# A 16-head self-attention unrolled into a flat order, with Q and K projections as three products of rounded parts

**Profile.** One profiled execution on the slowest core, in us unless ns is written; L12 is line 12 of the kernel. 1 busy time (PEld: TensorE's weight loads), 2 busy tenths in 40 slices (PEclk: granted clock), 3 DMA queues, 4 the chain that ended last, 5 costly groups with the idle time before them and its releaser, 6 DMA issues.

```text
span 1253.0 us, 19439 instructions
## 1 busy us (share of the span) xinstructions
PE 1102.8 (88%) x6442; PEld 662.8 (53%) x6442; DVE 796.5 (64%) x1429; ACT 719.8 (57%) x1508; POOL 210.2 (17%) x232
## 2 busy tenths in 40 slices
PE   2699999999999999999999998668999998897996
PEld 1455555555555555577676665443344333553454
DVE  3677777777777777737656753238988975674001
ACT  1577777777777777714444442115777767664230
POOL 3000000000000000023322223331111111233112
PEclk9999999999999999999999998777999989998998
DMA  5000000000000001000100000053213021210000
GB/s 116 30 30 30 30 29 29 29 29 29 29 29 29 29 29 58 2 13 1 33 12 1 1 1 1 4 145 85 50 36 85 1 46 38 56 42 2 0 17 17
DMA packets 41580, 39.96 MB, mean 32 GB/s; under 512 B 10192, under 2 KB 28560, under 8 KB 41521
## 3 DMA queue, kind: packets, MB, share of 16 engines
q1 hardware_dynamic: 40512, 35.65, 11.0%
q0 software_dynamic: 1008, 3.53, 0.9%
HBM read 23.12 MB, written 7.66 MB: 25 GB/s over the span
## 4 chain that ended last, share of the span: by engine, by line
PE 66%; issue 13%; DVE 10%; ACT 5%; POOL 4%; SPq 1%; DMA 1%; DVEq 0%; POOLq 0%; ACTq 0%
PE out_bank L858 9%; PE score_pair L834 9%; PE pt_bank L844 7%; PE score_pair L1125 6%; PE out_bank L1074 5%; PE proj_bank L815 3%; PE pt_bank L1053 3%; PE proj_bank L819 2%; PE proj_bank L810 2%; DVE split L1454 2%; DVE nmax L1558 2%; DVE arena L1628 2%; PE score_pair L932 2%; ACT split L1270 2%; PE score_pair L1030 2%
## 5 line engine op out<-in xcount | busy, mean ns | idle before, releaser
L1558 DVE TENSOR_REDUCE nmax<-score_pair 128x2 f32<-128x1024 f32 (+1 forms) x160 | 178.9, 1133 | 40.9 <-PE score_pair L1030 23.9
L1481 DVE TENSOR_REDUCE nmax<-score_pair 128x1 f32<-128x512 f32 x256 | 171.4, 680 | 34.4 <-PE score_pair L834 31.2
L834 PE MATMUL score_pair<-k_turn,split 128*128 128x512 f32 x512 | 176.4, 437 | 6.0 <-DVE k_turn L1465 6.0
L1298 ACT ACTIVATE arena<-score_pair,nmax 128x512 f32<-128x512 f32 x256 | 174.7, 685 | 5.2 <-DVE nmax L1481 3.5
L844 PEld LDWEIGHTS pt_bank<-ident,arena 128*128 128x128 f32 x1024 | 126.9, 141 | 54.8 <-issue 32.8
L844 PE MATMUL pt_bank<-ident,arena 128*128 128x128 f32 x1024 | 153.8, 273 | 0.5 <-ACT pt_sb L1310 0.5
L1384 ACT ACTIVATE arena<-pt_bank 128x512 f32<-128x512 f32 (+1 forms) x214 | 122.4, 597 | 47.2 <-PE pt_bank L1053 20.5
L1492 DVE COPY pt_sb<-pt_bank 128x512 f32<-128x512 f32 x128 | 87.4, 683 | 54.5 <-PE pt_bank L844 54.4
L858 PE MATMUL out_bank<-pt_sb,v_sb 128*64 128x512 f32 x512 | 117.6, 599 | 0.0
L710 POOL TENSOR_TENSOR rexp<-rden,ones 128x512 f32<-128x512 f32 x32 | 33.9, 1060 | 481.1 <-DVE rden L1485 481.1
L1030 PE MATMUL score_pair<-k_turn,split 32*128 32x512 f32 x256 | 88.3, 496 | 13.9 <-issue 7.7
(11 more groups left out here) (213 smaller groups left out, 1937.1 us busy)
## 6 DMA issues: line engine op xcount, KB each, us to landing
dense<-hT SPq DMA_DIRECT2D x32, 256.0 KB, 2.3
split<-rows_q SPq DMA_DIRECT2D x96, 64.0 KB
rows_q<-dense SPq DMA_DIRECT2D x16, 256.0 KB, 2.0
k_turn<-rows_k SPq DMA_DIRECT2D x48, 64.0 KB
wq_st<-in_L_xattn_wq SPq DMA_DIRECT2D x32, 64.0 KB, 1.9
wk_st<-in_L_xattn_wk SPq DMA_DIRECT2D x32, 64.0 KB, 1.9
wv_st<-in_L_xattn_wv SPq DMA_DIRECT2D x32, 64.0 KB, 2.0
rows_k<-dense SPq DMA_DIRECT2D x8, 256.0 KB, 4.0
```

The source lines that it names most:

```text
L834: last = nc.tensor.matmul(unit_bank(ph, a, j)[:, :], q_pair[h][:, a, q * P:(q + 1) * P], kk[:, a, :], start=n == 0, stop=n == 1)
L1298: nc.scalar.activation(probs[:, a, n // QT, n % QT, :], unit_bank(ph, a, n)[:, :], ACT.Exp, bias=nmax[:, a, n:n + 1], accum_out=den[:, a, ...
L1481: nc.vector.reduce_max(nmax[:, a, n:n + 1], unit_bank(ph, a, n)[:, :], AX.X, negate=True).then_inc(ph.rowmax, 1)
L1558: nc.vector.reduce_max(dst, src, AX.X, negate=True).then_inc(top_ready, 1)
```

**Old kernel.**

- Time, median of 3: 1261.53 us
- The profiled execution: its time, its span: 1254.76 us, 1253.0 us
- Busy over the span: PE, DVE, ACT, POOL: 1102.8, 796.5, 719.8, 210.2 us
- Busy in the stretch 300 to 500 us: PE, DVE, ACT, POOL: 182.14, 152.15, 151.15, 13.79 us
- Granted TensorE clock in that stretch: 1.00
- PE in that stretch, Q projection, V projection, RB turns, by the chain: 0.87, 0.89, 0.59 us per step
- ACT: exponential of a 128 x 512 tile, copy of a turned group, copy of V, half of Q (64 x 512): 685, 585, 598, 591 ns
- DVE: copy of a turned group, reciprocals of a step: 683, 203 ns
- POOL: tensor_tensor over 128 x 512, fp32: 1060 to 1270 ns
- Start: wait for the last constants on the chain; first score product: 7.58 us; at 35.91 us

**Task.**

```python
def _attention(x, cond, wq, wk, wv, wo, bo):       # first call: cond is x
    q = (x @ wq).reshape(B, Sq, N_HEADS, D_HEAD)   # 16 heads of 64
    k = (cond @ wk).reshape(B, Sk, N_HEADS, D_HEAD)
    v = (cond @ wv).reshape(B, Sk, N_HEADS, D_HEAD)
    attn = jnp.einsum('bqhd,bkhd->bhqk', q, k) * D_HEAD ** (-0.5)
    attn = jax.nn.softmax(attn, axis=-1)
    out = jnp.einsum('bhqk,bkhd->bqhd', attn, v).reshape(B, Sq, N_HEADS * D_HEAD)
    return out @ wo + bo
h = _layernorm(x, g1, b1)
x = _attention(h, h, wq1, wk1, wv1, wo1, bo1) + x   # <- here
h = _layernorm(x, g2, b2)
x = _attention(h, cond, wq2, wk2, wv2, wo2, bo2) + x
```

**Patch.** The loop becomes one flat list of parts (`DEEP`), which each engine goes through. The number behind the @ is the lag of a part: In step s, S0@0 makes the first score tile of step s, T6@2 turns group 6 of step s - 2, and QP@-1 projects Q for step s + 1. S is a score tile, T a group of turns, PV half of the V products, QP/KP/VP the projections, QH/KH the high parts (ScalarE), QS/KS the low parts (VectorE), VC the copy of V, OC the copy of the output, R the reciprocals of two tiles and their scaling, HS and WS the splits of features and weights.

- Q and K are projected as three fp32r products each, high x high, high x low and low x high, of weights and features that are split beforehand: the weights' two parts and the features' low part on GpSimd, the features' high part on ScalarE.
- The probabilities are scaled on GpSimd ahead of the turns, two tiles after each two reciprocals. The spread of the reciprocals, its turns, its copy and the multiplication of the output are gone; ScalarE copies the output instead.
- The copies of K's high part into the padded pair are four DMAs of 128 KB a step, no longer two copies on ScalarE and two on VectorE.
- All weights are loaded once at the start; features are read in place, not staged by DMA. The first layer norm waits only for its own two columns, and the remaining constants are loaded later.

The diff, added lines of the core only (the functions that they replace stand above):

```diff
+DEEP_STEP = """S0@0 T6@2 S1@0 T7@2 R3@1 QP0@-1 S2@0 T0@1 PV1@2 QH0@-1 S3@0 QS0@-1 T1@1 KP0@-1 OC0@2
+    S4@0 R0@0 T2@1 KH0@-1 S5@0 T3@1 KS0@-1 S6@0 R1@0 WS0@-2 T4@1 VP0@0 PV0@1 S7@0 VC0@0 T5@1 R2@0"""
+DEEP_POST = "O0 O1 O2 O3 U0 O4 O5 N0 O6 Y0 O7 U1"
+def deep_order():
+    out = [("HS", 0, 0), ("WS", 0, 0), ("WS", 1, 0), ("QP", 0, 0), ("QH", 0, 0), ("QS", 0, 0), ("KP", 0, 0), ("KH", 0, 0), ("KS", 0, 0)]
+    posts = order_of(DEEP_POST)
+    for s in range(WIDE_STEPS + 2):
+        for kind, n, lag in tokens(DEEP_STEP):
+            if 0 <= s - lag < WIDE_STEPS:
+                out.append((kind, s - lag, n))
+                if s >= WIDE_STEPS and kind in ("T", "PV") and posts:
+                    part, m = posts.pop(0)
+                    out.append((part, 1, m))
+        if s in (4, 12, 20):
+            out.append(("HS", s // 8 + 1, 0))
+        if s in (8, 10, 12, 14):
+            out.append(("BI", 1, (s - 8) // 2))
+    return out + [(part, 1, m) for part, m in posts]
...
+            deep_sources = [t["L0_xattn_" + n] for n in ("wq1", "wk1", "wv1")]
+            sp.dma_start(x[:, 0, :, :], t["x"][0].rearrange("(t p) d -> p t d", p=P)).then_inc(x_loaded[0], 16)
+            sp.dma_start(x[:, 1, :, :], t["x"][1].rearrange("(t p) d -> p t d", p=P)).then_inc(x_loaded[1], 16)
+            for c, n in ((LN_G[0], "L0_xattn_g1"), (LN_B[0], "L0_xattn_b1")):
+                sp.dma_start(cols[:, c:c + 1], t[n].rearrange("(p a) -> p a", a=1)).then_inc(first_cols, 16)
+            for w, src in zip(deep_w, deep_sources):
+                sp.dma_start(w[:, 0:P], src[:, 0:P]).then_inc(first_weights, 16)
+            for b in range(2, B):
...
+            for w, src in zip(deep_w, deep_sources):
+                sp.dma_start(w[:, P:8 * P], src[:, P:8 * P]).then_inc(deep_loaded, 16)
+            sp_pair_k(sp, 0)
...
+            for i in range(1, WIDE_STEPS):
+                sp_pair_k(sp, i)
+            sp.wait_ge(v_deep_full, WIDE_STEPS)
+            for w, n in ((wide_wq, "wq2"), (wide_wk, "wk2"), (wide_wv, "wv2")):
+                sp.dma_start(w, t["L0_xattn_" + n]).then_inc(wide_loaded, 16)
...
+        def sp_pair_k(sp, i):
+            sp.wait_ge(k_deep_high, i + 1)
+            wait(sp, deep_scores, 8 * (i - 1))
+            wait(sp, k_deep_paired, 64 * i)
+            for h in range(2):
+                for r in range(2):
+                    sp.dma_start(k_pair[h][own_half[r], i % 2, :].bitcast(F32), k_hi[own_half[h], i % 2, :].bitcast(F32)).then_inc(k_deep_paired, 16)
...
+        def pool_deep(pool, kind, i, n):
+            if kind == "WS":
+                if i == 0:
+                    pool.wait_ge(first_weights, 48)
+                if i == 1:
+                    pool.wait_ge(deep_loaded, 48)
+                wait(pool, k_deep_full, i - 1)
+                whole = dense[:, 0:4, :].rearrange("p (w z) s -> p w (z s)", w=2)[:, :, i % 8 * P:(i % 8 + 1) * P]
+                high, low = w_parts[:, i % 2, 0, :, :], w_parts[:, i % 2, 1, :, :]
+                nc.gpsimd.tensor_copy(high, whole).then_inc(w_deep_split, 1)
+                pool.wait_ge(w_deep_split, 2 * i + 1)
+                nc.gpsimd.tensor_tensor(low, whole, high.bitcast(F32), ALU.subtract).then_inc(w_deep_split, 1)
+            if kind == "HS":
+                pool.wait_ge(h_deep_high, i + 1)
+                nc.gpsimd.tensor_tensor(h_parts[i % 2][:, 1, :], hT[:, i, :], h_parts[i % 2][:, 0, :].bitcast(F32),
+                                        ALU.subtract).then_inc(h_deep_split, 1)
+            if kind == "R":
+                pool.wait_ge(deep_inverse, 4 * i + n + 1)
+                for j in (2 * n, 2 * n + 1):
+                    tile = probs_deep[:, i % 2, j, :]
+                    nc.gpsimd.tensor_scalar(tile, tile, rden[:, i % 2, j:j + 1], None, ALU.mult).then_inc(deep_probs, 1)
...
+        def pe_deep(pe, kind, i, n):
+            b, pair = divmod(i, HEADS // 2)
+            cols_of = slice(pair * P, (pair + 1) * P)
+            a = i % 2
+            if kind == "QP":
+                pe.wait_ge(w_deep_split, 2 * (i + 1))
+                pe.wait_ge(h_deep_split, b + 1)
+                wait(pe, v_deep_ready, i - 1)
+                for m, (mw, mh) in enumerate(((0, 0), (0, 1), (1, 0))):
+                    last = nc.tensor.matmul(proj_bank[:, :], w_parts[:, a, mw, 0, :], h_parts[b % 2][:, mh, :], start=m == 0, stop=m == 2)
+                last.then_inc(q_deep_full, 1)
+            if kind == "KP":
+                pe.wait_ge(q_deep_low, i + 1)
+                for m, (mw, mh) in enumerate(((0, 0), (0, 1), (1, 0))):
+                    last = nc.tensor.matmul(proj_bank[:, :], w_parts[:, a, mw, 1, :], h_parts[b % 2][:, mh, :], start=m == 0, stop=m == 2)
+                last.then_inc(k_deep_full, 1)
+            if kind == "VP":
+                pe.wait_ge(hT_ready, trn(0) + b + 1)
+                pe.wait_ge(k_deep_low, min(i + 2, WIDE_STEPS))
+                for c in range(QT):
+                    last = nc.tensor.matmul(proj_bank[:, c * P:(c + 1) * P], hT[:, b, c * P:(c + 1) * P], deep_w[2][:, cols_of],
+                                            start=True, stop=True)
+                last.then_inc(v_deep_full, 1)
+            if kind == "S":
+                if n == 0:
+                    pe.wait_ge(q_deep_low, i + 1)
+                    pe.wait_ge(k_deep_low, i + 1)
+                    pe.wait_ge(k_deep_paired, 64 * (i + 1))
+                wait(pe, deep_exp, 8 * i + n + 1 - 4)
+                if i == 0 and n in (2, 3):
+                    pe.wait_ge(hT_ready, n + 1)
+                h, q = divmod(n, QT)
+                for m, kk in enumerate((k_pair[h], k_low_pair[h])):
+                    last = nc.tensor.matmul(score_bank[n % 4], q_pair[h][:, a, q * P:(q + 1) * P], kk[:, a, :], start=m == 0, stop=m == 1)
+                last.then_inc(deep_scores, 1)
+            if kind == "T":
+                c, h = divmod(n, 2)
+                pe.wait_ge(deep_probs, 8 * i + 4 * (h + 1))
+                wait(pe, deep_pt_act if n % 2 else deep_pt_dve, 4 * i + n // 2)
...
+                    last = nc.tensor.transpose(pt_bank[n % 2][:, q * P:(q + 1) * P], probs_deep[:, a, h * QT + q, c * P:(c + 1) * P], ident[:, :])
+                last.then_inc(deep_turned, 1)
+            if kind == "PV":
+                if n == 0:
+                    pe.wait_ge(v_deep_ready, i + 1)
+                    wait(pe, deep_attn, i)
+                pe.wait_ge(deep_pt_dve, 4 * i + 2 * n + 2)
+                pe.wait_ge(deep_pt_act, 4 * i + 2 * n + 2)
+                for c in (2 * n, 2 * n + 1):
+                    for h in range(2):
+                        r = slice(h * DH0, (h + 1) * DH0)
+                        last = nc.tensor.matmul(out_bank[r, :], v_sb[:, a, c, r], pt_deep[:, c, h, :], start=c == 0, stop=c == QT - 1)
+                if n == 1:
+                    last.then_inc(deep_out, 1)
+            pe_post(pe, i, kind, n)
...
+        def act_deep(act, kind, i, n):
+            a = i % 2
+            if kind == "HS":
+                act.wait_ge(hT_ready, trn(0) + i + 1)
+                wait(act, k_deep_full, 8 * (i - 1))
+                nc.scalar.copy(h_parts[i % 2][:, 0, :], hT[:, i, :]).then_inc(h_deep_high, 1)
+            if kind == "QH":
+                act.wait_ge(q_deep_full, i + 1)
+                wait(act, deep_scores, 8 * (i - 1))
...
+                    last = nc.scalar.activation(dst[r, a, :], proj_bank[r, :], ACT.Copy, scale=s0)
+                last.then_inc(q_deep_high, 1)
+            if kind == "KH":
+                act.wait_ge(k_deep_full, i + 1)
+                wait(act, k_deep_paired, 64 * (i - 1))
+                nc.scalar.activation(k_hi[:, a, :], proj_bank[:, :], ACT.Copy).then_inc(k_deep_high, 1)
+            if kind == "VC":
+                act.wait_ge(v_deep_full, i + 1)
+                wait(act, deep_out, i - 1)
+                nc.scalar.activation(v_sb[:, a, :, :].rearrange("p c n -> p (c n)"), proj_bank[:, :], ACT.Copy).then_inc(v_deep_ready, 1)
+            if kind == "S":
+                act.wait_ge(deep_max, 8 * i + n + 1)
+                wait(act, deep_turned, 8 * (i - 2) + 7 + n // 4)
+                nc.scalar.activation(probs_deep[:, a, n, :], score_bank[n % 4], ACT.Exp, bias=nmax[:, a, n:n + 1],
+                                     accum_out=den[:, a, n:n + 1]).then_inc(deep_exp, 1)
+            if kind == "T" and n % 2:
+                act.wait_ge(deep_turned, 8 * i + n + 1)
+                nc.scalar.copy(pt_deep[:, n // 2, 1, :], pt_bank[1][:, :]).then_inc(deep_pt_act, 1)
+            if kind == "OC":
+                act.wait_ge(deep_out, i + 1)
+                nc.scalar.copy(outs_wide[:, i, :], out_bank[:, :]).then_inc(deep_attn, 1)
...
+            act.wait_ge(first_cols, 32)
...
+            for kind, i, n in DEEP:
+                act_deep(act, kind, i, n)
...
+        def dve_deep(dve, kind, i, n):
+            a = i % 2
+            if kind == "QS":
```

(76 more changed lines are left out.)

243 lines of the change are left out of this document (25 added, 218 removed).

**Predicted.** TensorE was taken as the bound: 13.2 us of work plus waits of 1.75, 1.6 and 0.7 us make a 17.2 us step, adding 50 us over 32 steps, less 8 at the start: 1303 us, range 1240 to 1335.

**After the run.** The kernel now needs 7.5% more time.

The kernel became slower. Its median is 1358.33 us (1349.21 to 1381.47, four runs), against 1270.88 us for the kernel before in the same comparison (1260.97 to 1292.91); the ratio is 1.0749, with an interval of 1.0629 to 1.0869.

A forecast was written before the change was run, and what follows sets the result against it.

The forecast's parts named there:

- TensorE's work falls to 13.2 us a step: In an attention step, TensorE's remaining pieces, with cheaper Q and K projections and no reciprocal turns, sum to 13.2 us.
- K's projection waits for Q's low part, V's for K's, and ScalarE is late through V's copy: In each step, TensorE stalls 1.75 us before K's projection and 1.6 before V's; T7's copy comes 0.7 us late for PV1.
- The step comes to 17.2 us: An attention step, work and waits together, takes about 17.2 us, 1.55 us longer than before, 50 us over 32 steps.
- The stage runs at full clock throughout: In the attention, the forecast started from a 15.65 us step at full granted clock and gave no time to a lower clock.
- The start gives back 8 us: At the kernel's start, the 7.58 us wait for the constants leaves the chain, saving about 8 us.
- GpSimd's scaling, some 10 us a step, fits: In each attention step, GpSimd's scaling of the probabilities takes some 10 us, fits and isn't the bound.

**Why the direction came out right and the size wrong.**

The kernel was forecast at 1303 us, 3% slower, and took 1358 us, 7.5% slower than the kernel before beside it (1271 us), outside the range of 1240 to 1335. The direction was no luck: the three new waits on which the forecast stood all came. What failed is the size of TensorE's work between them.

**The main cause of the outcome.** In the changed kernel a score tile's maximum on VectorE and its exponential on ScalarE stand in their queues at the very place where TensorE makes the tile. What stands behind them (the high and low parts of Q and K, the copies of V and of turned groups) waits for a fresh tile, although its own input is ready, and TensorE waits for that. The number that shows it: with TensorE's and GpSimd's order and all the work left as in the change, and only ScalarE's and VectorE's queues reordered, the time from the first to the last score product fell from 592.0 to 462.4 us and the kernel to 1230.7 us, 0.964 of the kernel before. The kernel before also had one list for all engines, but in it the exponentials were parts of their own (E0 to E7), most of them one to three tiles behind the scores, and ScalarE idled 0.7 us in 200 in front of them, against 86.2 with the change. The Trainium skill, "PSUM — Partial Sum Buffer", section "Engine vs sequencer instructions", says that the queues of ScalarE, VectorE and GpSimd are strictly first in, first out; the trace agrees: V's projection was done at 382.28 us, and its copy began at 386.24, after ScalarE had stood idle for 3.03 us in front of an exponential.

**TensorE's work falls to 13.2 us a step.** This is the step that failed. In a step at full clock TensorE was busy for 14.58 us, against 14.28 in the kernel before, and even in the reordered kernel, where it waits 0.16 us a step, for 14.07. The forecast summed pieces of an engine that runs through. Three kinds of piece took more:

- Behind a wait: the group of turns T7 0.63 us in place of 0.44, K's projection 0.96 for 0.70, V's 1.13 for 0.89, together 0.69. The kernel before had shown this price: its K projection, behind a wait of 1.4 us, took 1.13 us, where Q's of the same shape took 0.87.
- Right behind V products: the two score tiles there 0.67 and 0.68 us in place of 0.47, together 0.41. The change cuts the V products in two, so there are two such places where there was one. The turns of the reciprocals stood there before, at 0.59 us, where other four turns took 0.44; the forecast took all 0.59 off.
- The V products: two halves of 1.87 us in place of 3.58, 0.16 more.

Together that is 1.26 us. It is not the reader that costs: VectorE also stood waiting for S4, and S4 took 0.47 us; and in the reordered kernel the two score tiles behind V products took 0.66 and 0.67 as well. The Trainium skill, "TensorE: Matmul & The Clock Gate", gives a lone bf16 matmul of 512 columns (398 + 512) / 2.4, so 379 ns, under "Single matmul latency", and 216 ns from one isolated matmul to the next under "Back-to-back issue gap"; the difference, an estimate of 0.16 us for a piece that can't overlap with one ahead of it, is near the 0.19 to 0.26 us measured behind a wait.

**K's projection waits for Q's low part, V's for K's, and ScalarE is late through V's copy.** The first two happened where they were forecast. K's projection began 394.40 - 392.21 = 2.19 us behind the end of S3 (forecast 2.2), V's 399.42 - 395.37 = 4.05 us behind the end of K's (forecast 4.3). The third had its cause right and its place wrong: not PV1 waited for the copy of T7, but T7 for the copy of T5, whose bank it needs and which is queued behind V's copy. TensorE idled 1.25, 1.31 and 0.84 us at the three places and 0.29 us more at T1, for GpSimd, 3.7 us in all, against 4.05 forecast.

**The step comes to 17.2 us.** It was 18.27 us: 1.38 us more of TensorE's work, 1.26 of it in the pieces above, and 0.36 us less of waits.

**The stage runs at full clock throughout, assumed without a reason.** It did not. Over the stage the granted clock averaged 0.96, against 1.00 before, and with the two queues reordered 0.99. From one V projection to the next, 19 steps took 18.27 to 18.32 us; ten took 19.17 to 20.62 us, together 12.6 us more, with a mean granted clock of 0.91 or 0.92. The two longest, 19.90 and 20.62 us, also hold other work of GpSimd (15.8 and 15.9 us busy in place of 13.4), which in the reordered kernel made steps of 15.44 and 16.06 us at a clock of 1.00, so a part of the 12.6 us is not the clock's. In the one around 469 us the clock was at its lower level (0.50 from 470 to 472 us) right behind the wait at K's projection, and a score tile and a turned group took 0.85 us each, about twice 0.47 and 0.44. The steps at full clock have the same waits, so what makes the clock fall in some and not in others stays open.

**The start gives back 8 us.** It gave 5.7 us (first score product at 30.2 us, before 35.9).

**GpSimd's scaling, some 10 us a step, fits.** It fits, but was under-sized: a tile took 1562 ns, where 1060 to 1270 was assumed, so 8 tiles and the weights' split are 13.6 us a step. With the scaling cut to 16 of 512 columns the stage was only 4.4 us shorter, so this cost little here; in a better order it is the next limit.

**Sum.** Forecast were +50 us in the steps and -8 at the start. The profiled executions show +98.1 and -5.7. Of the 98.1 us, 84 are 32 steps of 18.27 in place of 15.65 us, and 12.6 the ten longer steps. Another 15.5 us are in the second layer, whose attention is unchanged, where TensorE ran near its lower clock level for 70 us in place of about 32. What the order of the parts in TensorE's own list costs beside the queues was not settled alone: with TensorE's list changed too and the reciprocals early, but one list for all, the step was still 16.6 us.

**What to carry to other kernels.**

A list of parts that all engines share is easy to keep free of deadlock, but where a consumer's part is tied to the producer's it has the producer's timing. Look at the idle time in front of each engine's own parts, and where it waits for the freshest tile while older work stands behind it, let that engine take the fresh tile one or two places later, as a part of its own or in an order of its own. Less work on an engine brings nothing while a loop through other queues sets the step: here TensorE lost 0.59 us of turns and got two cheaper projections, and the step still rose from 15.65 to 18.27 us; with the other two queues reordered it was 14.24. When a chain is summed, give each piece behind a wait its price beside the wait itself, 0.19 to 0.26 us here, read from a piece that stands behind a wait in the profile before; and expect the next stall under the one that you remove.

**What the runs showed of the hardware.**

- A GpSimd tensor_scalar over 128 x 512 fp32 with a column of scalars took 1562 ns, more than its tensor_tensor over the same shape in the kernel before (1060 to 1275 ns), though it reads one tile in place of two. The Trainium skill, "GPSIMD Engine Reference", section "4.1 Engine selection", has GpSimd's one-input work roughly at line rate and its two-input work about twice as slow as VectorE's; for this operation the measurement says otherwise.
- With waits of 1.25, 1.31 and 0.84 us in each step, the granted clock of a stretch of 522 us averaged 0.97, and in nine of its steps 0.91 or 0.92. With all the work, an order in which the waits were 1.25, 0.74 and 0.37 us, and early reciprocals, it was 1.00 from 100 to 500 us; with hardly a wait (383.66 of 393 us busy in the kernel with two reordered queues) it was 1.00 too.
- Three fp32r products of 128 x 512 took 0.69 us, one fp32 product of the same shape 0.87, both in a stream; behind a wait 0.96 and 1.13.
